# Four AdaLN layers on one core: new PSUM banks at three stage ends, a reordered mixing stage, and best lists turned by TensorE

### Which function is being tuned?

```python
# layer 1, routing: two experts per token, then of each row's tokens the best CAP for each expert
top, at = jax.lax.top_k(prob, 2)
score = prob where the expert was chosen, else below zero
# layer 2, attention: per row and head
p = softmax(causal(q @ k.T / 8));  out = p @ v;  x = x + gate * (out @ wo)
# layer 2, mixing: r = sigmoid, k squared after relu
r = jax.nn.sigmoid(jnp.einsum('btc,dc->btd', xr, W_r))
k = jnp.einsum('btc,dc->btd', xk, W_k)
k_act = jnp.square(jax.nn.relu(k))
out = r * jnp.einsum('btc,dc->btd', k_act, W_v)
```

### What does the change do?

**Routing.** `hit` is made by one operation (onehot 0 minus 1 plus onehot 1) and `score` is prob plus hit; two operations go. The SP DMAs from `best` to `cand` go: PE turns `best` (128x80) into bank 4, DVE copies it to `bestT` (80x128), PE turns its four pieces of 32 columns into bank 4 again, DVE copies these to `cand`. The two fills go to DVE's front, ahead of its wait for the softmax. Of the two `by_expert` products one goes to POOL, one to ACT, both behind a wait for `score`; PE waits for both ahead of the rank matmul. SP waits for the last MAX8 before it loads the next expert weights.

```diff
 def moe_pe(pe):
                 last = pe.transpose(bank[5][:, 128 * g:128 * g + 128], ...
             last.then_inc(sem("routing_pe"), 1)
+            pe.wait_ge(sem("routing_dve"), BEST)
+            pe.transpose(bank[4][0:CAP, 0:128], best[:, :], ident[:, :]).then_inc(sem("routing_pe"), 1)
+            pe.wait_ge(sem("routing_dve"), BEST_READ)
+            for j in range(B):
+                last = pe.transpose(bank[4][0:E, 128 + CAP * j:128 + CAP * j + CAP], bestT[:, E * j:E * j + E],
+                                    ident[0:CAP, 0:CAP])
+            last.then_inc(sem("routing_pe"), 1)
...
+            pe.wait_ge(sem("expert_ids"), 2)
             for i in range(2 * TILES):
 def moe_act(act):
+            act.wait_ge(sem("routing_dve"), SCORED)
+            nc.scalar.activation(by_expert[:, :, E:2 * E], chosen, ACT.Copy,
+                                 scale=token_ids[:, 2 * TILES:2 * TILES + 1]).then_inc(sem("expert_ids"), 1)
 def moe_dve(dve):
+            nc.vector.memset(cand[:, :, CAP:], -3.0)
+            L(nc.vector.memset(ones[:, :], 1.0))
             dve.wait_ge(sem("moe_softmax"), 1)
...
-            L(nc.vector.tensor_tensor(hit[:, :, :], onehot[:, 0, :, :], onehot[:, 1, :, :], ALU.add))
-            L(nc.vector.tensor_tensor(prob[:, :, :], prob[:, :, :], hit[:, :, :], ALU.mult))
-            L(nc.vector.tensor_scalar(hit[:, :, :], hit[:, :, :], -1.0, None, ALU.add))
+            L(nc.vector.scalar_tensor_tensor(hit[:, :, :], onehot[:, 0, :, :], -1.0, onehot[:, 1, :, :],
+                                             ALU.add, ALU.add))
...
-            nc.vector.memset(cand[:, :, CAP:], -3.0)
-            nc.vector.memset(ones[:, :], 1.0).then_inc(sem("moe_best"), 1)
-            nc.vector.tensor_tensor(by_expert[:, :, 0:E], chosen, ...
-            nc.vector.tensor_scalar(by_expert[:, :, E:2 * E], chosen, ...
-            dve.wait_ge(sem("moe_spread"), 16 * B)
+            dve.wait_ge(sem("routing_pe"), BEST_TURNED)
+            nc.vector.tensor_copy(bestT[:, :], bank[4][0:CAP, 0:128]).then_inc(sem("routing_dve"), 1)
+            dve.wait_ge(sem("routing_pe"), LISTS)
+            L(nc.vector.tensor_copy(cand[:, :, 0:CAP],
+                                    bank[4][0:E, 128:128 + B * CAP].rearrange("e (j c) -> e j c", c=CAP)))
 def moe_sp(sp):
-            sp.wait_ge(sem("moe_best"), 1)
-            for j in range(B):
-                sp.dma_start(cand[:, j, 0:CAP], best[E * j:E * j + E, :]).then_inc(sem("moe_spread"), 16)
+            sp.wait_ge(sem("routing_dve"), BEST)
 def moe_pool(pool):
+            pool.wait_ge(sem("routing_dve"), SCORED)
+            nc.gpsimd.tensor_tensor(by_expert[:, :, 0:E], chosen,
+                                    token_ids[:, 0:2 * TILES].unsqueeze(2).to_broadcast([128, 2 * TILES, E]),
+                                    ALU.mult).then_inc(sem("expert_ids"), 1)
```

```diff
+        def turn_bank(u, f):
+            return ((6, 6, 6, 0, 6), (6, 0, 6, 0, 6), (6, 4, 5, 6, 4))[u - UNITS + 3][f] if u >= UNITS - 3 else 6
 def att_transpose(pe, u, f):
...
-            if f == 2:
-                pe.wait_ge(sem("pt_ready_dve"), u + 1)
-            elif u or f:
-                pe.wait_ge(sem("pt_ready"), 4 * u + max(f - 1, 0) + (f == 1))
+            held = [n for n in range(max(0, 5 * u + f - 6), 5 * u + f) if turn_bank(*divmod(n, 5)) == into]
...
-                last = pe.transpose(bank[6][:, 128 * i:128 * i + 128],
+                last = pe.transpose(bank[into][:, 128 * i:128 * i + 128],
```

```diff
+        def mix_banks(b):
+            return (bank[7], bank[6]) if b == 1 else (bank[5], bank[4])
 def mix_products(pe, b):
-            if b:
-                pe.wait_ge(sem("x_ready"), 16 + b)
+            if b >= 2:
+                pe.wait_ge(sem("x_ready"), 16 + (0, 0, 1, 3)[b])
 def mid_pe(pe):
+            ln_centred(pe, 5, 3)
+            mix_products(pe, 0)
+            ln_variance(pe, 5, 3)
 def mid_act(act):
+            ln_squared(act, 5, 3)
+            mix_opened(act, 0)
+            ln_root(act, 5, 3)
...
 def mid_dve(dve):
+            mix_inputs(dve, 1)
+            ln_normed(dve, 5, 3)
...
 def mid_pool(pool):
+            mix_squares(pool, 0)
+            mix_moves(pool, 2)
+            ln_scaled(pool, 5, 3)
+            mix_moves(pool, 3)
+            mix_squares(pool, 1)
+            mix_squares(pool, 2)
...
```

```diff
+        def win_turned_in(W, u, half):
+            return 2 if u == W.units - 1 and half else 7
 def win_transpose(pe, W, a, u, half):
-            if u or half:
+            into = win_turned_in(W, u, half)
+            if into == 7 and (u or half):
                 pe.wait_ge(sem("win_pt_read"), W.at("win_pt_read", u, half))
```

More of the change, by code:

```diff
@@ L1318, in transposed @@
                 act.wait_ge(sem("pt_raw"), 5 * u + f + 1)
-                nc.scalar.activation(softT[:, 512 * f:512 * f + 512], bank[6][:, :], ACT.Copy) \
+                nc.scalar.activation(softT[:, 512 * f:512 * f + 512], bank[turn_bank(u, f)][:, :], ACT.Copy) \
                   .then_inc(sem("pt_ready"), 1)
@@ L1620, in win_scores @@
                 pe.wait_ge(sem("win_exp"), W.at("win_exp", u))
+            elif W.start["win_pt_read"]:
+                pe.wait_ge(sem("win_pt_read"), W.start["win_pt_read"])
             if mask is not None:
@@ L1692, in win_transposed @@
             act.wait_ge(sem("win_pt"), W.at("win_pt", u, half + 1))
-            nc.scalar.activation(a["softT"][0:a["keys"], 512 * half:512 * half + 512], bank[7][0:a["keys"], :],
+            nc.scalar.activation(a["softT"][0:a["keys"], 512 * half:512 * half + 512],
+                                 bank[win_turned_in(W, u, half)][0:a["keys"], :],
                                  ACT.Copy).then_inc(sem("win_pt_read"), 1)
@@ L1845, in mid_act @@
                     kv_take(act, f + 1)
-                if norm:
+                if 2 <= s <= B:
                     ln_root(act, 6, s - 1)
@@ L1867, in mid_dve @@
                     ln_normed(dve, 6, s - 1)
+                if s == 1:
+                    mix_inputs(dve, 3)
                 if s >= 2:
```

92 lines of the change are left out of this document (51 added, 41 removed).

### What does the profiler show before the change?

How to read it: one execution, slowest core, us unless ns; L and a number is a source line. 1 busy time by engine, 2 the same in 40 slices (tenths; PEclk the granted TensorE clock), 3 DMA queues, 4 the chain that set the end, 5 groups by cost and what they waited for, 6 DMA issues and landing times.

```text
span 1353.6 us, 30609 instructions
## 1 busy us (share of the span) xinstructions
PE 1155.9 (85%) x11572; PEld 710.7 (53%) x11572; DVE 863.2 (64%) x2306; ACT 887.3 (66%) x2382; POOL 664.8 (49%) x678
## 2 busy tenths in 40 slices
PE   7973177858999999999879899997899879899978
PEld 5431167824555555555434666663566633566643
DVE  4468811357777777777463899894667734666743
ACT  4672011227887888888667788884888852789962
POOL 1021065527676776776240222223988820888820
PEclk8996568979999999999999899998999999999999
DMA  9002124430000000000030222220011100011100
GB/s 335 10 0 62 60 83 161 157 103 0 2 1 1 1 1 1 1 1 1 1 144 1 72 73 73 72 61 33 23 30 29 30 8 0 22 30 25 28 15 31
DMA packets 30336, 60.38 MB, mean 45 GB/s; under 512 B 5443, under 2 KB 17227, under 8 KB 29550
## 3 DMA queue, kind: packets, MB, share of 16 engines
q1 hardware_dynamic: 28142, 56.68, 13.5%
q0 software_dynamic: 2048, 1.74, 0.5%
HBM read 45.36 MB, written 6.55 MB: 38 GB/s over the span
## 4 chain that ended last, share of the span: by engine, by line
PE 61%; ACT 16%; DVE 12%; issue 6%; POOL 2%; another core or an unknown queue 1%; DMA 1%; SPq 0%; ACTq 0%; DVEq 0%; POOLq 0%
ACT win_soft_local L1686 7%; PE bank L1234 5%; PE pair L1180 4%; PE bank L1221 4%; PE bank L1654 4%; PE bank L1635 4%; PE bank L1191 3%; PE bank L2454 3%; PE pair L1645 2%; PE bank L2153 2%; ACT win_sq_local L2235 2%; PE pair L1183 2%; PE bank L1674 2%; PE bank L1666 2%; PE pair L1191 2%
## 5 line engine op out<-in xcount | busy, mean ns | idle before, releaser
L1462 POOL TENSOR_TENSOR rope_part<-rope_part,rope_tab 128x512 f32<-128x512 f32 x64 | 81.5, 1273 | 91.5 <-DVE rope_part L1376 91.5
L2375 POOL TENSOR_TENSOR win_part<-win_part,scaled_tab 128x512 f32<-128x512 f32 x64 | 92.0, 1437 | 64.5 <-DVE win_part L2312 64.3
L1720 POOL TENSOR_TENSOR win_soft_alibi<-win_soft_alibi,win_inv_alibi 128x384 f32<-128x384 f32 x64 | 52.8, 826 | 138.7 <-DVE win_inv_alibi L1709 138.7
L1686 ACT ACTIVATE win_soft_local<-bank,win_neg_max_local,rq 128x128 f32<-128x128 f32 x256 | 114.1, 475 | 0.0
L1221 PEld LDWEIGHTS bank<-ident,soft 128*128 128x128 f32 x640 | 69.6, 140 | 80.0 <-ACT softT L1319 44.0
L1303 ACT ACTIVATE soft<-bank,neg_max 128x256 f32<-128x256 f32 (+3 forms) x224 | 110.9, 511 | 1.0 <-DVE neg_max L1382 0.9
L1221 PE MATMUL bank<-ident,soft 128*128 128x128 f32 x640 | 102.0, 282 | 7.4 <-ACT softT L1319 3.7
L1474 POOL TENSOR_SCALAR soft<-soft,exp_inv 128x128 f32<-128x128 f32 (+1 forms) x128 | 95.4, 762 | 11.0 <-DVE exp_inv L1406 11.0
L278 POOL TENSOR_SCALAR h<-ln_norm,mod 128x512 f32<-128x512 f32 x28 | 24.2, 867 | 153.7 <-DVE ln_norm L262 153.7
L1382 DVE CUSTOM_DVE_ANT_0 bank<-bank,att_mask 128x128 f32<-128x128 f32 (+3 forms) x224 | 98.3, 498 | 0.0
L1319 ACT ACTIVATE softT<-bank 128x512 f32<-128x512 f32 x128 | 77.7, 607 | 9.0 <-PE bank L1221 6.7
(11 more groups left out here) (406 smaller groups left out, 3290.1 us busy)
## 6 DMA issues: line engine op xcount, KB each, us to landing
sloped<-in_alibi_bias SPq DMA_DIRECT2D x22, 384.0 KB, 3.3
moe_w<-in_moe_w SPq DMA_DIRECT2D x8, 960.0 KB
y_tok<-in_moe_w SPq DMA_DIRECT2D x8, 960.0 KB
v_even<-v_odd SPq DMA_DIRECT2D x32, 128.0 KB, 2.2
moe_w<-in_alibi_bias SPq DMA_DIRECT2D x10, 384.0 KB, 3.3
v_even<-v_odd SPq DMA_DIRECT2D x32, 96.0 KB, 2.2
y_dram<-zeros SPq DMA_DIRECT2D x8, 256.0 KB
htok_dram<-htok SPq DMA_DIRECT2D x2, 1024.0 KB
```

The costliest lines, as they stand in the source:

```text
L1462: nc.gpsimd.tensor_tensor(rope_part[2 * piece + 1][:, :], rope_part[2 * piece + 1][:, :], rope_tab[:, 2 * piece + 1, :], ALU.mult).then_in ...
L1686: nc.scalar.activation(a["soft"][u % 2][:, j, :], tile, ACT.Exp, bias=low, scale=rq[:, u % 2, j:j + 1], accum_out=a["sum"][:, u % 2, j:j + ...
L1720: nc.gpsimd.tensor_tensor(a["soft"][u % 2][:, js, :], a["soft"][u % 2][:, js, :], a["inv"][:, u % 2, js].unsqueeze(2).to_broadcast([128, 4 ...
L2375: nc.gpsimd.tensor_tensor(swapped, swapped, scaled_tab[:, 2 * j + 1, :], ALU.mult) \
```

### What were the times without the change?

| what | value |
|---|---|
| three runs, us | 1355.19, 1360.74, 1364.13; median 1360.74 |
| the profiled execution | 1355.46 us, its span 1353.6 |
| busy: PE, DVE, ACT, POOL | 1155.9, 863.2, 887.3, 664.8 us |
| TensorE weight loads (PEld) | 710.7 us, beside PE |
| mean granted TensorE clock | 0.940 |
| instructions PE, DVE, ACT, POOL | 11572, 2306, 2382, 678 |

### What did the forecast say?

PE's stream was taken to bound the kernel, so edits pay only where PE waits or is idle. Terms −2.2, −3.75, −0.5 and −2.9 sum to −9.35, rounded to −9.4: 1360.74 to 1351.3 us, range 1342.5 to 1359.0.

### Did it help?

Run time went down by 0.55%.

The changed kernel takes 1352.43 us, the median of 12 runs (1346.71 to 1356.17), against 1359.05 for the kernel before, 12 runs in the same session (1351.47 to 1366.08). The ratio is 0.9945, 95% interval 0.9925 to 0.9966: 4.6 to 10.2 us less. A second session of the same two kernels gave 1349.84 against 1359.66, ratio 0.9929, 0.9904 to 0.9954. So it is faster by 0.55 and 0.71 per cent, inside the 1% that was called no change.

The account below looks back on a forecast made before the run.

Parts of the forecast that it names:

- Routing, −2.2: Routing: fewer operations and on-chip turns replacing DMAs bring the first merge 2.2 us earlier; bounds −1.2 to −3.8.
- The step that the weights wait for POOL's end: Routing: DVE's two weight operations are blocked until POOL's by_expert product, priced 2.04 us, ends; then 0.27 for the weights.
- The lists: Routing, last MAX8 to first merge: PE turns and DVE copies replace the DMAs, 2.3 us instead of 4.52.
- the two saved operations: Routing: dropping two hit and score operations ends the score 1.13 us earlier, but the stall behind POOL makes that worth nothing.
- Attention, −3.75: Attention's last units, 29 to 31: bank waits of PE and ACT vanish, 3.75 us less; bounds −2.5 to −4.5.
- Mid stage, −0.5: Mid stage: reordering rows delays row 0 but frees row 1, 0.5 us less; bounds −1.2 to +1.5.
- Row 0's delay of 2.15: Mid stage: ACT's root, 1.35, and its wait for PE, 0.8, put row 0's last add 2.15 us later.
- row 1's lead of 0.8: Mid stage: row 1, no longer waiting for row 0's add, ends its add 0.8 us earlier, carried by DVE.
- Windows, −2.9: Ends of three window stages: second half starts 0.50 after the first, 0.97 us saved each, 2.9 together.
- (C): Whole kernel: gain only about 4 us, as the expert loop absorbs routing's gain or the mid stage loses; chance 0.09.
- (D): Expert loop: slower, as low clock costs 1.67 us per group, up to 1371 with twelve more such groups; chance 0.04.
- (B): Whole kernel: over 13.6 us gained, about 1345, because fewer waits keep PE's granted clock up; chance 0.25.

Follow-up runs that it names:

- Mid alone: Only the mid stage's reordering from the change, put on the kernel before; 1354.65 us, ratio 0.9960 (0.9939 to 0.9980).
- the single parts: Four kernels, each the kernel before plus one part of the change: routing 1353.3 us, attention banks 1356.51, mid order 1354.65, window banks 1359.21.
- windows alone: Only the window stages' bank changes, put on the kernel before; 1359.21 us, ratio 0.9993 (0.9965 to 1.0021).

### Why was the prediction right, point by point?

- **The sum.** Forecast −9.4 and 1351.3; the stretches add up to −10.4, and by the ratios the time fell by 7.5 and 9.6 in the two sessions. All four terms have their sign and lie inside their bounds. The forecast had no term for the 2.7 of the fall at the first local stage, which most profiles with the change show, nor for falls that it may spare; that the time came out so near it is in part luck.
- **Routing, −2.2, measured −2.70.** The step that the weights wait for POOL's end is right: 1.70 against 0.27. By the rule cited from the Trainium skill, page "SBUF — State Buffer", section "🔬 SBUF: two separate sides", a full block was due, and the trace agrees, 127.63 against 127.51; the 0.47 of the earlier trace rows was only the rest of a POOL operation that had begun earlier. POOL's product took 1.91, not 2.04, and the combined hit operation 0.69, not 0.75. So the copy came 3.57 behind the hit operation's start, where 3.92 had been put and 3.88 stood before. The lists took 2.14 where 2.3 was put. That the two saved operations are worth nothing was off by 0.3; without the stall they are worth 1.18 (3.88 − 2.70).
- **Attention, −3.75, measured −3.91.** Up to unit 31's scores it gave 0.9 (3.91 less 3.02) where 0.98 was put. From there to the variance of (5, 1) it was 3.02 where 2.78 was put: of these 0.59 up to ACT's scaling (8.62), exactly the step, and 2.4 behind it for 2.19.
- **Mid stage, −0.5, measured −0.89.** Row 0's delay of 2.15 came as 2.0 and row 1's lead of 0.8 as 1.1. The near match of the delay is luck. ACT's root was put at 1.35 and its wait for PE at 0.8; the wait was 0.26, and the gate came 1.24 later for DVE. The other 0.74 is DVE's second step beside POOL's move, which the forecast put at nothing here, though it priced the same kind of stall in the routing. It also missed a second chain, row 0's values behind row 1's products on PE, so that taking the root away wins only 0.35. Row 1 was not carried by DVE's inputs of 1.51 each either: they took 0.75, and its add waited 1.68 for PE's values.
- **Windows, −2.9, measured −2.86**, 0.95 to 0.96 each where 0.97 was put.
- **The rivals.** (C) falls in both its forms: the routing gain passes the expert loop, and the mid stage doesn't lose. (D) falls, and its price was wrong too: with the clock up from the loop's first group the loop is not shorter in either profile, so a first group at the low level doesn't show the 1.67. (B) had the right agent, since single clock falls are worth 1.2 to 2.7, but the change doesn't lift the clock as a whole: in the second session its runs have a mean granted clock of 0.935, those of before 0.936. It seems to spare some falls at the four ends and to bring one at the first local stage.
- **What stays open.** Mid alone came out 5.4 us faster, of which its stretch explains 0.9, and the single parts' times add up to more than the whole. The granted clock goes a part of the way. In the 35 runs of the kernel before in that session, a mean clock lower by 0.001 goes with about 1.0 us more (correlation −0.77); they have 0.9346 in the mean, mid alone 0.9366, windows alone 0.9320. Taking that out brings the gains of routing, attention, mid and windows from 5.4, 4.8, 5.4 and 0.7 in the mean times to 2.2, 3.8, 3.4 and 3.4, an estimate from these runs. Mid stays too high, and why the clock differed, or what brings the fall at the first local stage, the runs don't settle.

### What carries over to other kernels?

Judge an edit of a few microseconds by the stretch that it touches, from one named instruction to another, in two or three profiles: here those stretches repeat to 0.1 us where PE's clock doesn't fall, while the whole time scatters by 10 to 15. Look for falls of the clock outside these stretches too, place by place over several profiles: one that goes with the change can hide among those that come and go. When work is moved to POOL, look at what DVE does in that moment: here operations with two SBUF inputs ended only behind POOL's instruction, and a start of POOL one step later was free. When a stage is reordered, follow each engine's queue to the second-longest chain: taking ACT's root out of row 0's way won only 0.35, since PE's values, behind another row's products, came next.

### What did the runs show of the hardware?

The same code shows two lengths for one short stretch, by whether PE's granted clock falls to its 1.2 GHz level in it or, at a local end, just ahead of it: the mid stage 25.25 or 26.9, the alibi's end 9.55 or 11.25, a local end 4.79 or 5.98. Where it falls changes from execution to execution at most places, and at the start of the first local stage it goes mostly with the kernel (six of eight against one of six). In the falls shown here PE had stood idle for part of the microseconds before; in mid alone it was busy 1.11 of the 3.00 us from 687. Beside a POOL operation, DVE operations with two SBUF inputs took 1.70 instead of 0.27 (routing) and 1.43 instead of 0.69 (mid stage), while a copy from PSUM and a MAX8 kept their 0.69. And the start-up ahead of the routing varied as much as any part of the change was worth: the hit operation began between 124.08 and 129.26 us in the profiles.
